# Four chained attention-and-gate layers on one core: balancing in three stretches, a shared mixture, and a last projection by channel slices

### Which function is being tuned?

```python
# layer 0: the gate's branch is a SwiGLU with low-rank factors on its weights (width 1792)
d = silu(linear(xn, gate_w * (gate_su @ gate_sv))) * linear(xn, up_w * (up_su @ up_sv))
g = silu(linear(d, down_w * (down_su @ down_sv)))
# layer 1: the gate's branch has 4 streams of 128 channels and a 4x4 matrix for each token
Z = H_res_logits / 0.1
for _ in range(50):                                # Sinkhorn balancing
    u = -logsumexp(Z + v[..., None, :], axis=-1)
    v = -logsumexp(Z + u[..., :, None], axis=-2)
H_res = (1 - g) * I + g * exp(Z + u + v)
x_pre = einsum('btnc,btn->btc', x_streams, H_pre);  y = x_pre @ W_branch
out = einsum('btij,btjc->btic', H_res, x_streams) + einsum('btc,btn->btnc', y, H_post)
# layer 3: 32 heads of 16 channels, rotary positions, causal; then
attn_out = ctx @ out_w + out_b                     # out_w 512x512
x = x + attn_out * silu(x_base + lora)             # the mixture of low-rank experts
```

### What does the change do?

It has four parts.

1. Layer 0's down projection becomes a stage (Down) and is woven, in the block that was its own, with the loads, score matmuls and row maxima of the first three head groups of layer 0's attention (18 maxima units).
2. The balancing runs 24 iterations on batch 0 alone, 26 on both batches, 24 on batch 1 alone: 74 rounds of 6 steps, 444 in all in place of 300. The last step of a round now writes in storage order. Batch 0's mixture, output projection, norm and next projection can be emitted ahead of the last stretch.
3. Two of the four token tiles of each mixture go to ACT (scaling, 32 activations of 128x128 for a batch) and POOL (8 additions of 128x512 for a batch); DVE keeps the other two.
4. The last output projection (Closing) goes by channel slices, each as soon as its heads are done, accumulating in four banks; the bias term is added to x ahead of time on POOL. The table of turns is another one throughout.

```diff
+class Down(Stage):
+    def pe(self, pe, t):
+        i, k = divmod(t, self.parts)
...
+        mm = partial(pe, self.g.banks.at(self.fills[i]), lambda part, c: self.gated[:, part, c, i * P:(i + 1) * P],
+                     lambda part, c: self.w[:, part, c, :], range(self.chunks), PRODUCTS, 4 * k, 4 * k + 4)
+    def act(self, act, t):
+        i, k = divmod(t, self.parts)
+        if k == 0 and i > 0:
+            act.wait_ge(self.made.sem, self.made.at + i)
+            act.activation(self.sl[:, i - 1, :], self.g.banks.at(self.fills[i - 1]), ACT.Silu).then_inc(self.out.sem, 1)
...
+class Closing(Stage):
+        self.work = [("bias",), ("turn", 0), ("turn", 1)]
+        for c in range(KC):
+            self.work += [("mul", c, i) for i in range(NI)]
+            if c + 2 < KC:
+                self.work.append(("turn", c + 2))
...
+            for x, y in PRODUCTS:
+                mm = pe.matmul(g.banks.at(self.fills[i]), self.ot[:, c % 2, x, i * P:(i + 1) * P], self.wo(y, c),
+                               start=c == 0 and (x, y) == PRODUCTS[0], stop=c == KC - 1 and (x, y) == PRODUCTS[-1])
...
 class Streams
+    def scale(self, act, k):
+        g, i, j = self.g, 2 + k // self.N, k % self.N
+        if k == 0:
+            act.wait_ge(self.done.sem, self.done.at + 13)
+        wait_pos(act, self.summed.sem, self.summed.at + k - 1)
+        for m in range(self.N):
+            op = act.activation(g.h_scaled[k % 2][:, m * P:(m + 1) * P], self.xn[:, i, j * P:(j + 1) * P], ACT.Copy,
+                                scale=g.h_mix[:, self.b, i, m * self.N + j:m * self.N + j + 1])
+        op.then_inc(self.scaled.sem, 1)
+
+    def pool(self, pool, t):
...
+        pool.wait_ge(self.scaled.sem, self.scaled.at + k + 1)
+        pool.tensor_tensor(g.h_sums[i], g.h_sums[i], g.h_scaled[k % 2], ALU.add).then_inc(self.summed.sem, 1)
...
-        elif t >= self.mix_at and t < self.mix_at + NI * 4:
+        elif t >= self.mix_at and t < self.mix_at + 2 * n:
...
 class Balance(Stage):
+    ALONE = 24
     def __init__(self, g, streams):
-        self.g, self.streams, self.steps = g, streams, 6 * Streams.ITERS
-        self.balanced = g.signals.take("h_balanced", self.steps)
-        self.ticks = range(self.steps)
+        together = Streams.ITERS - self.ALONE
+        self.rounds = [(0, 1)] * self.ALONE + [(0, 2)] * together + [(1, 2)] * self.ALONE
+        self.joined = 6 * self.ALONE
+        self.over = 6 * Streams.ITERS, 6 * len(self.rounds)
+        self.ticks = range(6 * len(self.rounds))
...
-            op = dve.tensor_tensor(bycol, bycol, inverse.rearrange("p (t j) -> p t j", j=n).unsqueeze(3)
-                                   .to_broadcast([P, NT, n, n]), ALU.mult)
+            op = dve.tensor_tensor(whole, whole, inverse.rearrange("p (t j) -> p t j", j=n).unsqueeze(2)
+                                   .to_broadcast([P, tiles, n, n]), ALU.mult)
...
+FIRST_TURNS = "q4 d6 " + "m1 d5 " * 6 + "t1 " + "m1 d5 " * 6 + "t1 d2 " + "m1 d3 " * 6 + "t1 d3"
...
-        o31 = Outward(g, h[3], 1, lambda part, c: wo[:, part, c, :], o_rows[:, 0, :], att(1), sl[:, 0], done(a31),
-                      r31.ready(), [], store)
+    o31 = Closing(g, 1, lambda part, c: wo[:, part, c, :], o_rows[:, 0, :], att(1), sl[:, 0], a31, r31, n31, region,
+                  [(p31.made, len(p31.chunks)), (p31.v_made, p31.v_units)], store)
...
-                   "s": [some_of(s0, 0, s0.gate_at), some_of(s1, 0, s1.pre_at), all_of(balance),
-                         some_of(s0, s0.gate_at, s0.ticks[-1] + 1), some_of(s1, s1.pre_at, s1.ticks[-1] + 1)], "r": [all_of(x) for x in (r20, r21, r30, r31)]}
+               "s": [all_of(s0)], "u": [all_of(s1)], "y": [all_of(balance)],
+               "r": [all_of(x) for x in (r20, r21, r30, r31)]}
```

More of the change, by code:

```diff
@@ L513, in _ @@
                 pipeline(pool, low_part, gated_low)
[L515 to L529, removed]
+        finish(dt, wd)
 class Count:
@@ L1030, in sp, with __init__, step, heads_done @@
         if i is not None and self.store is not None:
+            sp.wait_ge(self.added.sem, self.added.at + i + 1)
+            sp.dma_start(self.store[:, self.b * NI + i, :], self.g.x_res[:, self.b * NI + i, :]).then_inc(self.stored.sem, 16)
+class Closing(Stage):
+    def __init__(self, g, b, wo, row, att, sl, attend, branch, norm, region, free, store):
+        self.g, self.b, self.wo, self.row, self.att, self.sl = g, b, wo, row, att, sl
+        self.attend, self.branch, self.norm, self.free, self.store = attend, branch, norm, free, store
+        self.ot, self.scratch = view(region, 0, (2, 2, T), F16), view(region, 1024, (NI, D), F32)
+        s = g.signals
+        self.biased, self.based = s.take("z_biased", NI), s.take("z_based", NI)
+        self.turned, self.hi, self.lo = s.take("z_turned", KC), s.take("z_hi", KC), s.take("z_lo", KC)
+        self.used, self.made = s.take("z_used", KC), s.take("z_made", NI)
+        self.gated, self.added, self.stored = s.take("z_gated", NI), s.take("z_added", NI), s.take("z_stored", 16 * NI)
+        self.work = [("bias",), ("turn", 0), ("turn", 1)]
[3 more added lines that the diff above has]
+                self.work.append(("turn", c + 2))
+        self.at = {w: t for t, w in enumerate(self.work)}
+        self.last = [self.at["mul", KC - 1, i] for i in range(NI)]
+        self.ticks = range(len(self.work) + 3)
+        self.turn_fills, self.fills = {}, {}
+    def step(self, t):
+        return self.work[t] if 0 <= t < len(self.work) else ("none",)
+    def heads_done(self, c):
+        return self.attend.groups * (c + 1) // KC
+    def needs(self, t):
+        w = self.step(t)
+        if w[0] == "bias":
+            return [(self.branch, self.branch.ticks[-1])]
+        if w[0] == "turn":
+            return [(self.attend.outs, 2 * self.heads_done(w[1]) - 1)]
+        return ()
+    def plan(self, t):
+        w = self.step(t)
+        if w[0] == "turn":
+            self.turn_fills[w[1]] = self.g.banks.fill(self.lo, w[1] + 1, (self, t + 2))
+        if w[0] == "mul" and w[1] == 0:
+            self.fills[w[2]] = self.g.banks.fill(self.gated, w[2] + 1, (self, self.last[w[2]] + 1))
+    def pe(self, pe, t):
+        g, w = self.g, self.step(t)
+        if w[0] == "turn":
+            c = w[1]
+            pe.wait_ge(self.attend.normed.sem, self.attend.normed.at + self.heads_done(c))
+            g.banks.free(pe, self.turn_fills[c])
+            for i in range(NI):
+                mm = pe.transpose(g.banks.at(self.turn_fills[c])[:, i * P:(i + 1) * P], self.att[:, i, c * P:(c + 1) * P],
+                                  g.ident[:, :])
+            mm.then_inc(self.turned.sem, 1)
+        if w[0] == "mul":
+            c, i = w[1:]
+            if c == 0:
+                g.banks.free(pe, self.fills[i])
+            if i == 0:
+                pe.wait_ge(self.lo.sem, self.lo.at + c + 1)
+            for x, y in PRODUCTS:
+                mm = pe.matmul(g.banks.at(self.fills[i]), self.ot[:, c % 2, x, i * P:(i + 1) * P], self.wo(y, c),
+                               start=c == 0 and (x, y) == PRODUCTS[0], stop=c == KC - 1 and (x, y) == PRODUCTS[-1])
+            if c == KC - 1:
+                mm.then_inc(self.made.sem, 1)
+            elif i == NI - 1:
+                mm.then_inc(self.used.sem, 1)
+    def act(self, act, t):
+        w = self.step(t - 1)
+        if w[0] == "turn":
+            c = w[1]
+            if c == 0:
+                for count, n in self.free:
+                    act.wait_ge(count.sem, count.at + n)
+            act.wait_ge(self.turned.sem, self.turned.at + c + 1)
+            wait_pos(act, self.used.sem, self.used.at + c - 1)
+            act.activation(self.ot[:, c % 2, 0, :], self.g.banks.at(self.turn_fills[c]), ACT.Copy).then_inc(self.hi.sem, 1)
+    def dve(self, dve, t):
+        g, w = self.g, self.step(t - 2)
+        if w[0] == "turn":
+            c = w[1]
+            dve.wait_ge(self.hi.sem, self.hi.at + c + 1)
+            dve.tensor_tensor(self.ot[:, c % 2, 1, :], g.banks.at(self.turn_fills[c]), self.ot[:, c % 2, 0, :],
+                              ALU.subtract).then_inc(self.lo.sem, 1)
+        if t - 1 in self.last:
+            i = self.last.index(t - 1)
+            dve.wait_ge(self.made.sem, self.made.at + i + 1)
+            dve.wait_ge(self.based.sem, self.based.at + i + 1)
+            dve.tensor_tensor(self.att[:, i, :], g.banks.at(self.fills[i]), self.sl[:, i, :], ALU.mult
+                              ).then_inc(self.gated.sem, 1)
+        if t - 2 in self.last:
+            i = self.last.index(t - 2)
+            x = g.x_res[:, self.b * NI + i, :]
+            dve.wait_ge(self.gated.sem, self.gated.at + i + 1)
+            dve.tensor_tensor(x, x, self.att[:, i, :], ALU.add).then_inc(self.added.sem, 1)
+    def pool(self, pool, t):
+        if t > 0:
+            return
+        for count, n in (self.branch.ready(), (self.norm.normed, NI), *self.free):
+            pool.wait_ge(count.sem, count.at + n)
```

(145 more changed lines are left out.)

306 lines of the change are left out of this document (138 added, 168 removed).

### Where does the old version spend its time?

One profiled execution on the slowest core, in us unless ns is written; L12 is line 12 of the kernel. 1 busy time (PEld: TensorE's weight loads), 2 busy tenths in 40 slices (PEclk: granted clock), 3 DMA queues, 4 the chain that ended last, 5 costly groups with the idle time before them and its releaser, 6 DMA issues.

```text
span 1268.8 us, 19873 instructions
## 1 busy us (share of the span) xinstructions
PE 1050.2 (83%) x7480; PEld 444.8 (35%) x7480; DVE 834.3 (66%) x1475; ACT 565.0 (45%) x797; POOL 328.4 (26%) x516
## 2 busy tenths in 40 slices
PE   2889999897898997865535639899899988999998
PEld 2434444343333444531211302223233234434344
DVE  6322222001786884798997999888978787876874
ACT  2533333100565664502123335858645767354671
POOL 2145444001776311000002136360000042011230
PEclk9989999998698998786657758999999999999999
DMA  8421220001321011020000032140012111220200
GB/s 306 143 73 55 72 75 25 1 1 49 89 64 35 26 37 60 14 63 22 16 0 1 27 102 74 48 148 28 20 35 69 51 44 39 64 76 26 69 17 34
DMA packets 54899, 69.72 MB, mean 55 GB/s; under 512 B 9526, under 2 KB 43444, under 8 KB 54800
## 3 DMA queue, kind: packets, MB, share of 16 engines
q1 hardware_dynamic: 50828, 58.57, 14.7%
q0 software_dynamic: 3984, 9.98, 2.8%
HBM read 49.45 MB, written 18.82 MB: 54 GB/s over the span
## 4 chain that ended last, share of the span: by engine, by line
DVE 30%; PE 30%; issue 4%; ACT 4%; POOL 3%; DMA 3%; SPq 1%; ACTq 0%; DVEq 0%; POOLq 0%
DVE w_mx L1320 14%; PE w_banks L667 8%; PE w_po L1250 7%; PE w_banks L1230 4%; PE w_banks L1202 3%; DVE w_region L1933 2%; ACT w_pr L1270 2%; PE w_banks L1190 2%; PE w_banks L1584 2%; DVE w_region L1893 1%; DVE w_region L1930 1%; DVE w_region L1928 1%; DVE w_region L1926 1%; DMA w_ks<-stack_scratch 1%; DVE w_region L1924 1%
## 5 line engine op out<-in xcount | busy, mean ns | idle before, releaser
L1320 DVE TENSOR_REDUCE w_mx<-w_banks 128x2 f32<-128x1024 f32 (+3 forms) x352 | 368.6, 1086 | 94.0 <-PE w_banks L1202 92.6
L1270 ACT ACTIVATE w_pr<-w_banks 128x1024 f32<-128x1024 f32 (+1 forms) x312 | 304.2, 1014 | 214.3 <-PE w_banks L1230 201.9
L1308 POOL TENSOR_SCALAR_AFFINE_SELECT w_pr<-w_pr 128x512 f32<-128x512 f32 (+1 forms) x184 | 107.8, 591 | 396.1 <-ACT w_pr L1270 396.1
L1230 PE MATMUL w_banks<-w_qs,w_ks 49*128 49x512 f16 (+7 forms) x832 | 125.4, 346 | 42.9 <-DVE w_mx L1320 30.3
L1202 PE MATMUL w_banks<-w_ks,w_qs 48*128 48x512 f16 (+7 forms) x832 | 139.4, 351 | 25.1 <-DVE w_mx L1320 11.3
L1250 PE MATMUL w_po<-w_pr,w_vz 128*17 128x512 f32 (+7 forms) x1152 | 142.8, 533 | 17.1 <-DVE w_vz L909 6.7
L78 PE MATMUL f_pp<-xt,sl_region 128*128 128x512 f16 x672 | 149.2, 383 | 2.4 <-POOL sl_region L504 2.4
L480 DVE TENSOR_TENSOR sl_region<-sl_region,f_pp 128x512 f32<-128x512 f32 x28 | 19.3, 688 | 120.3 <-ACT sl_region L495 120.3
L78 PEld LDWEIGHTS f_pp<-xt,sl_region 128*128 128x128 f16 x672 | 65.2, 99 | 83.8 <-issue 5.6
L1230 PEld LDWEIGHTS w_banks<-w_qs,w_ks 49*128 49x128 f16 (+1 forms) x832 | 36.0, 97 | 147.1 <-issue 58.3
L1190 PE MATMUL w_banks<-mask_half,ident_half 64*128 64x128 bf16 (+1 forms) x768 | 64.7, 248 | 17.9 <-DMA w_ks<-stack_scratch 8.6
(11 more groups left out here) (221 smaller groups left out, 1478.9 us busy)
## 6 DMA issues: line engine op xcount, KB each, us to landing
stack_scratch<-sl_region SPq DMA_DIRECT2D x102, 128.0 KB
w_qs<-stack_scratch SPq DMA_DIRECT2D x96, 96.0 KB, 2.3
sl_region<-in_L_gu SPq DMA_DIRECT2D x14, 512.0 KB
w_stage<-in_L_w POOLq DMA_DIRECT2D x36, 128.0 KB, 2.4
sl_region<-in_L_down SPq DMA_DIRECT2D x14, 256.0 KB
stack_scratch<-p_qk SPq DMA_DIRECT2D x24, 128.0 KB
w_ks<-stack_scratch SPq DMA_DIRECT2D x32, 96.0 KB, 2.5
bw_stage<-in_L_w SPq DMA_DIRECT2D x4, 640.0 KB, 10.1
```

The lines of the kernel that those rows point to most:

```text
L1230: mm = pe.matmul(g.banks.pair_at(f)[:, half, at:at + T - q0], g.ks[base:base + self.rows + 1, k_slot, k_place, j * P:(j + 1) * P], g.qs[ba ...
L1270: act.activation(g.probs.at(self.pr_fill[s])[:, :, 0:width], g.banks.pair_at(self.s_fill[s])[:, :, 0:width], ACT.Exp, scale=self.a.scale). ...
L1308: pool.affine_select(out=diagonal, in_=diagonal, compare_op=ALU.is_ge, fill=0.0, base=0, pattern=pattern, channel_multiplier=-1).then_inc( ...
L1320: dve.tensor_reduce(out, g.banks.pair_at(self.m_fill[m])[:, :, 0:heads * keys].rearrange("q h (p k) -> q h p k", k=keys), AX.X, ALU.max).t ...
```

### What were the times without the change?

| | us |
|---|---|
| time, median of 3 runs | 1274.34 |
| lowest, highest | 1271.59, 1277.91 |
| profiled execution, its own time | 1270.83 |
| its span in the profile | 1268.8 |
| PE busy in the span | 1050.2 (83%) |
| DVE busy | 834.3 (66%) |
| ACT busy | 565.0 (45%) |
| POOL busy | 328.4 (26%) |
| mean granted clock of TensorE | 0.908 |

### What did the forecast say?

The prediction took VectorE to bound the middle and PE the stretches before and behind. Gains of 20 us from overlap, 8 from maxima and 4 from slices sum to 32 us, about 1242 us; it predicted 1243, within 1222 to 1270.

### Did it help?

The edit saved 3.6% of the run time.

| | before | after |
|---|---|---|
| time, median, us | 1274.34 | 1228.34 |
| lowest to highest, us | 1271.59 to 1277.91 | 1225.6 to 1230.94 |
| span of the profiled execution, us | 1268.8 | 1225.9 |
| DVE busy, us | 834.3 (66%) | 828.4 (68%) |
| PE busy, us | 1050.2 (83%) | 1033.1 (84%) |

The ratio is 0.9637, 95% interval 0.9605 to 0.967: 46 us faster. DVE has 76 instructions more (1551 for 1475) and 5.9 us less in its union of busy time.

A forecast was written before the change was run, and what follows sets the result against it.

The forecast's parts named there:

- VectorE sets the pace in the middle: From 600 to 650 us DVE is busy 45.90 of 50 us, PE 21.89; before and behind, PE is fuller.
- A round on one batch costs 1.5 us: Balancing on VectorE: 48 one-batch rounds take 72 us and 26 full ones 53 us, 22 us more than before.
- The mixture gives the same back: Mixture on VectorE: 64 fewer instructions, at a mean of 347 ns before, take 17 to 22 us off.
- DVE's work stays even: VectorE's own work stays about even: 22 us more balancing against 17 to 22 us less mixture.
- The overlap is worth 20 us: Balancing uses DVE's idle 21 us from 450 to 500 us; batch 0's next work runs beside the last stretch: 20 us.
- Maxima beside the down projection: Maxima ahead of the weave relieve its start, but their score matmuls lengthen the down projection: some 8 us remain.
- The last slices: At the last output projection slices change little, since PE is busy 47.29 of 50 us there: 4 us.
- The way to a slower end: 144 extra steps delay layer 1's maxima, second batch's mixture 30 us later: about 1285 us; slower by over 0.5%: 0.09.

### Why was the prediction right, and which terms were mis-sized?

The forecast was 1243 us, within 1222 to 1270; the kernel took 1228.34. The main cause of the 46 us is the order of the balancing on VectorE (DVE): it is split into a stretch on batch 0 alone, a joint one and a stretch on batch 1 alone, and woven into other work. With batch 0's own stretch put back beside the joint one the kernel is 35 us slower, with batch 1's 26 us; with both and the mixture put back it is 63 us slower than changed and 17 us slower than before. The mechanism of the forecast was right, but its sizes were not: the main term was less than half of what it measured, and three smaller ones were too large or did not show. That the sum came near owes something to these errors having opposite signs.

**VectorE sets the pace in the middle, TensorE on both sides.** Right. The stretch from the end of layer 0 to the end of layer 1's batch 0 shrank from 187 to 145 us, and in it DVE is busy 87% before and 90% after, PE 53% and 57%. In the 93 us ahead of it PE was the fuller engine before (82.1 us, DVE 67.2), and so it was in the 114 us of layer 2's batch 0 (102.2, DVE 98.1); the 75 us in between, layer 1's batch 1, are DVE's still (68.1, PE 48.4). The granted clock rose only from 0.67 to 0.74 in the stretch.

**A round on one batch costs 1.5 us, so the rounds cost 22 us more.** Right: 1.50 us, 20.6 us more.

**The mixture gives the same back, 17 to 22 us.** This term missed. The 64 instructions taken off DVE gave 10.9 us back, as the mean of those left rose from 347 to 438 ns (the median is 344 ns, the longest took 1416): GpSimd's additions ran at the same time, and DVE instructions with two SBUF inputs waited for them. With the whole mixture on VectorE and GpSimd's additions gone, the mean was 342 to 345 ns and the kernel only 9 us slower.

**DVE's work stays even.** Right. Its union of busy time fell by 5.9 us, and the busy times of its groups sum to 873.9 us for 867.5. The two differ because interleaved steps overlap their neighbours: a balancing multiply of 0.21 us starts at 500.81 us, and the next instruction already at 500.94.

**The overlap is worth 20 us.** This is the term that was mis-sized most. The forecast counted the idle time that batch 0's own stretch could fill, 21 us of a 50 us window, and treated that and batch 1's own stretch as one gain. They are two. Work moved to the window before takes its whole length off the full engine's stretch: 21 us ran there at no cost, and with it moved back the stretch had 25.7 us more DVE work and 10.3 us more DVE idle time. Work moved behind batch 0's chain takes its length off the way to that point, 15.6 us, and also fills waits: with it moved back DVE idled 27.7 us in place of 14.3. The two together are worth some 54 us, an estimate that takes the parts to add: the 63 us of all three edits less the 9 of the mixture alone. Of the 63, the 20.6 us of extra rounds go off, which leaves the 42 us by which the stretch shrank.

**Maxima beside the down projection bring 8 us.** Too large. The down projection grew from 74 to 84 us, and layer 0 ended 4.6 us (batch 0) and 2.6 us (batch 1) earlier. With the same maxima in a block of their own behind the projection the kernel took 14 us more, so the overlap itself works; before, the units already had other work beside them.

**The last slices bring 4 us.** Not resolved. With the last projection done whole again the kernel took 4 us more, with overlapping intervals, and its last stage 1.3 us more in the trace. That stage is 78.5 us in the changed kernel and was 75.3 before, so no gain shows there.

**The way to a slower end: the extra steps are paid on the path, the second batch's mixture comes 30 us later, about 1285 us.** This is what happens without the interleaving. With the steps in one piece and the mixture on DVE, the mixture's last instruction starts 34 us later than before (777.1 us for 743.4), and the kernel took 1290.69 us.

What stays open is the split among the other parts. With the two stretches and the mixture put back, the maxima, the slices and the rest of the new table are still in, and the kernel is 17 us slower than before where the extra rounds are 20.6 us, so these parts bring at most some 4 us in sum, an estimate. By the spans of the two traces it is 20.5 us slower, which leaves them nothing. Outside the stretch the traces of the changed kernel and the one before differ by about 1 us in all. No run undid the split itself.

### What carries over to other kernels?

A long chain of short dependent instructions is best spread over the places where its engine waits, even when cutting it up adds work: here 20.6 us of extra steps bought some 54 us, and in one piece they were a loss. Count the gain twice where it arises twice: once for work moved into an earlier window that had room, and once for work moved behind the point that the next stage waits for. When a half of an elementwise job goes from VectorE to GpSimd, price what stays on VectorE with the two running side by side, not alone.

### What did the runs show of the hardware?

GpSimd's additions and VectorE's instructions with two SBUF inputs held each other up. These are GpSimd's first lines of the changed kernel from 615 us on; L1985 is its addition for the mixture:

```profile
start us, us, engine line op out<-in xcount [idle before <-releaser]
617.23 5.38 POOL L1985 TENSOR_TENSOR w_base_row<-w_base_row,w_region 128x512 f32<-128x512 f32 x4 [7.48 <-ACT w_region L1971]
622.95 1.26 POOL L1985 TENSOR_TENSOR w_v_row<-w_v_row,w_region 128x512 f32<-128x512 f32 x1 [0.34 <-ACT w_region L1971]
...
```

VectorE's, in the same time; L2071 is the mixture, L2115 to L2124 are the balancing:

```profile
start us, us, engine line op out<-in xcount [idle before <-releaser]
...
615.39 0.23 DVE L2121 TENSOR_TENSOR w_region<-w_region 128x64 f32<-128x64 f32 x1
...
617.83 0.75 DVE L2117 TENSOR_TENSOR w_region<-w_region 128x64 f32<-128x64 f32 x1
...
619.63 0.25 DVE L2119 TENSOR_REDUCE w_region<-w_region 128x16 f32<-128x64 f32 x1
619.80 3.22 DVE L2071 SCALAR_TENSOR_TENSOR w_region<-sl_region,w_region 128x128 f32<-128x128 f32 x4
622.95 0.24 DVE L2124 RECIPROCAL w_region<-w_region 128x16 f32<-128x16 f32 x1
623.22 1.07 DVE L2121 TENSOR_TENSOR w_region<-w_region 128x64 f32<-128x64 f32 x1
...
624.47 1.13 DVE L2071 SCALAR_TENSOR_TENSOR w_region<-sl_region,w_region 128x128 f32<-128x128 f32 x4
```

Beside an addition the multiply of a balancing step takes 0.75 or 1.07 us instead of 0.23, and four mixture instructions 3.22 us instead of 1.13. The reduction at 619.63 us and the reciprocal at 622.95, with one tensor input, keep their 0.25 and 0.24 us. It goes the other way too, in batch 1's mixture. GpSimd, then VectorE:

```profile
698.84 8.92 POOL L1985 TENSOR_TENSOR w_base_row<-w_base_row,w_region 128x512 f32<-128x512 f32 x4 [26.73 <-ACT w_region L1971]
```

```profile
695.15 7.44 DVE L2071 SCALAR_TENSOR_TENSOR w_region<-sl_region,w_region 128x128 f32<-128x128 f32 x28
```

The first of these four additions took 4.87 us where the shortest takes 1.26: it ended 1.1 us behind the last of 28 mixture instructions that followed one another without a gap, each of 343 to 350 ns. The Trainium skill's page "SBUF — State Buffer", section "SBUF: two separate sides", says that VectorE and GpSimd take a shared pair of ports as an exclusive lock for a whole instruction, which on VectorE's side concerns, beside its faster two-port modes, instructions with two SBUF inputs against a GpSimd instruction that reads SBUF. The trace agrees: the multiply that began at 623.22 us ended 0.08 us behind GpSimd's addition of 1.26 us. Where VectorE's instructions followed without a gap, the addition waited for all that were left of them and not for one.

Halving the data of a step saved little of its time. The two reductions fell from 284 and 375 to 216 and 259 ns, the reciprocal of 16 values in place of 32 from 352 to 250 ns, and an undisturbed multiply took 0.21 to 0.23 us against 292 ns in the mean on both batches. The Trainium skill's page "VectorE: DVE Perf Modes", section "The TRN2 errata — SBUF-src ops pay a fixed extra latency per instruction", gives (N + 151) / 0.96 ns for a float32 tensor_tensor addition, an estimate of 224 ns for 64 elements and 291 ns for 128; the trace's multiplies agree.

The last step of a round now reads and writes its values in storage order. On both batches it took 318 ns in the mean (296 in the kernel with the mixture on VectorE alone) where it took 392 ns before, with strided values.
